# Row maxima of attention scores from 64-row products of two heads on the two row halves of TensorE's array, in place of a 128-row product for each head

## The chip, the core and the metric

The kernel runs on one core of a Trainium2 chip. The time is device microseconds (us) of one execution. The engines are named as the profile names them: PE is TensorE (matrix products; PEld its weight loads), DVE is VectorE, ACT is ScalarE, POOL is GpSimd, SP issues the DMAs. PSUM is the memory that PE writes its products to; it is used here as eight banks of 128 partitions x 512 float32.

## What is computed

Cross-attention of 2 batches, 512 queries, 1024 keys, model width 256, 16 heads of 64, then a projection, a residual and a layer norm, all in float32. Cut to what matters:

```
qh = (q @ W_qs).reshape(B, Lq, N_HEAD, K_DIM)      # q is x, 2 x 512 x 256
kh = (k @ W_ks).reshape(B, k.shape[1], N_HEAD, K_DIM)   # k and v are ctx, 2 x 1024 x 256
vh = (v @ W_vs).reshape(B, v.shape[1], N_HEAD, V_DIM)
attn = jnp.einsum('bqhd,bkhd->bhqk', qh, kh) / temperature      # sqrt(64)
attn = jax.nn.softmax(attn, axis=-1)
out = jnp.einsum('bhqk,bkhd->bqhd', attn, vh).reshape(B, Lq, N_HEAD * V_DIM)
out = out @ fc_w + fc_b
x = out + residual
return (x - mu) * jax.lax.rsqrt(var + LN_EPS) * ln_g + ln_b
```

The maximum that softmax subtracts from a row of scores need not be exact: it only keeps the exponentials in range, since the same number stands in the numerator and in the sum.

## The kernel before

**Numbers in two parts.** A float32 operand is split into a high part, rounded to the type fp32r, and a low part, the rest. A product is then hi by hi, plus lo by hi, plus hi by lo. fp32r products of 512 columns are single instructions; those on plain float32 (`times_v`, `denominators`) are two instructions each.

**Phases.** The work is cut into 16 phases, one for each pair of heads and batch, and run as a software pipeline by `run_phases`: phase n takes the scores and exponentials of pair n (`attend`), the projections, the row maxima and the turning of V for pair n + 1 (`prepare`), and the product with V, the division and the output projection for pair n - 1 (`finish`). Ahead of phase 0 stands one that only prepares (`ph.first`, n = -1), behind phase 15 one that only finishes. Phase 0 prepares and attends but finishes nothing, phases 1 to 14 do all three, phase 15 prepares nothing. The order on each engine is written out by hand in its `phase` function, and semaphores tie the engines together. PE's is the longest.

**Operands of the scores.** For each head `qa` holds the high part of q (already scaled) twice, in rows 0 to 63 and again in rows 64 to 127; `ka` holds the high part of k in rows 0 to 63 and its low part in rows 64 to 127. So one product of all 128 rows (L404 in `scores`) gives hi x hi + hi x lo. The second product (L406) has 65 rows: low part of q by high part of k (`qb`, `kb`), and a row that adds the negated maximum.

**The sweep.** The maxima for pair n + 1 are taken ahead, in `sweep_piece` (L370): 16 pieces a phase, each a 128-row product of 128 queries by 512 keys of one head, first all eight of head 0 and then those of head 1, in turn into the two PSUM banks `sweep[0]` and `sweep[1]`. Piece i waits until DVE has reduced piece i - 2 (`piece_done`), so that one bank is filled while the other is read. DVE reduces each piece to one column (`pieces_max`, L710) and, after eight, takes the smaller of the negated halves (`negmax`, L714). `max_row` (L390) turns such columns into a row of PSUM by four transposes, and ACT keeps it in `qb` (`keep_row`, L585). `scores(0)` of a phase waits for the row of head 0, `scores(8)` for the row of head 1. `max_row(0)` stands on PE after `scores(12)`, when four pieces of head 1 are still to come; `max_row(1)` stands in the next phase.

**Where pieces stand on PE.** They stand between the other steps from `scores(6)` on: around `times_v` (L419: for two heads, two instructions each, with outputs on partitions 0 to 63 and 64 to 127, so that each uses half of the columns of the array), around `turn_v` (L358, transposes of V) and `project_v` (L315). In the phase that only prepares they stand one after another. `project_out` (L450) ends a phase and waits for DVE's low part of the heads (`heads_lo`, L736), which stands between pieces on DVE.

Of the kernel before, what the change touches and what calls it, by code (L numbers as in the profile page):

```python
# [20 lines left out]
F32 = mybir.dt.float32  # L21
F32R = mybir.dt.float32r
ALU = mybir.AluOpType
ACT = mybir.ActivationFunctionType
AX = mybir.AxisListType

P = 128
B, LQ, LK, D = 2, 512, 1024, 256
HEADS, DH = 16, 64
# [3 lines left out]
QT = LQ // P  # L33
KT = LK // P
KH = LK // 512
CHUNKS = 2 * KT
SWEEPS = 2 * QT * KH
SCALE = float(DH) ** -0.5
EPS = 1e-5
PRODUCTS = ((0, 0), (0, 1), (1, 0))  # L40
# [32 lines left out]
def build(nc, x, ctx_in, W_qs, W_ks, W_vs, fc_w, fc_b, ln_g, ln_b, out):  # L73
    stack = ExitStack()
    with stack:
# [218 lines left out]
        def _(eng):  # L294
# [25 lines left out]
            def phase(ph):  # L320
# [38 lines left out]
                                                   vT[:, half * 512 + i * P:half * 512 + (i + 1) * P], ident[:, :])  # L359
                    last.then_inc(vback_done, 1)  # L360

                def sweep_piece(i):
                    if not ph.prepare:
                        return
                    head, qt, half = i // (KH * QT), i // KH % QT, i % KH
                    if i == 0:
                        eng.wait_ge(qk_lo, 6 * nxt + 6)
                    if not (ph.first and i < 2):
                        eng.wait_ge(piece_done, SWEEPS * nxt + i - 1)
                    nc.tensor.matmul(sweep[half][:, :], qa[other][:, head, qt * P:(qt + 1) * P],  # L370
                                     ka[other][:, head, half * 512:(half + 1) * 512],
                                     start=True, stop=True).then_inc(sweep_done, 1)

                def max_row(head):

                    if (head == 0 and not ph.prepare) or (head == 1 and not ph.attend):
                        return
                    if head == 0:
                        eng.wait_ge(max_done, 2 * nxt + 1)
                        if ph.attend:  # L380
                            eng.wait_ge(row_kept, 2 * n + 2)
                    else:
                        eng.wait_ge(max_done, 2 * n + 2)
                        if ph.finish:
                            eng.wait_ge(recip_done, n)
                        else:
                            eng.wait_ge(row_kept, 2 * n + 1)
                    for qt in range(QT):
                        column = negmax[:, head, qt:qt + 1]
                        last = nc.tensor.transpose(row[0:DH + 1, qt * P:(qt + 1) * P],  # L390
                                                   column.broadcast_to([P, DH + 1]),
                                                   ident[:, :])
                    last.then_inc(row_done, 1)
# [60 lines left out]
                if ph.first:  # L454
                    project_q()
                    project_k(0)
                    project_k(1)
                    project_v(0)
                    project_v(1)
                    eng.wait_ge(kb_ones, 2)  # L460
                    for i in range(SWEEPS):
                        sweep_piece(i)
                        if i == 5:
                            turn_v(0)
                        if i == 7:
                            turn_v(1)
                        if i == 11:
                            max_row(0)
                    return
                scores(0)  # L470
                scores(1)
# [11 lines left out]
                scores(5)  # L483
                project_v(0)
                scores(6)
                sweep_piece(0)
                sweep_piece(1)
                times_v(3)
                if not ph.attend:
                    denominators()  # L490
                sweep_piece(2)
                scores(7)
                max_row(1)
                sweep_piece(3)
                project_v(1)
                sweep_piece(4)
                scores(8)
                times_v(4)
                sweep_piece(5)
                scores(9)  # L500
                sweep_piece(6)
                times_v(5)
                sweep_piece(7)
                scores(10)
                sweep_piece(8)
                times_v(6)
                sweep_piece(9)
                scores(11)
                sweep_piece(10)
                times_v(7)  # L510
                sweep_piece(11)
                scores(12)
                max_row(0)
                sweep_piece(12)
                turn_v(0)
                scores(13)
                sweep_piece(13)
                turn_v(1)
                sweep_piece(14)
                scores(14)  # L520
                sweep_piece(15)
                scores(15)
                project_out(0)
                project_out(1)

            run_phases(eng, phase)
# [2 lines left out]
        def _(eng):  # L529
# [12 lines left out]
            def phase(ph):  # L542
# [3 lines left out]
                def hi_parts(group, head):  # L546

                    if not ph.prepare:
                        return
                    if head == 0:  # L550
                        eng.wait_ge(qk_done, 3 * nxt + group + 1)
                    src = aux[group % 2][head * DH:(head + 1) * DH, :]
                    if group == 0:
                        nc.scalar.activation(qa[other][0:DH, head, :], src, ACT.Copy, scale=SCALE)  # L554
                        nc.scalar.activation(qa[other][DH:P, head, :], src, ACT.Copy, scale=SCALE).then_inc(qk_hi, 1)  # L555
                    else:
                        at = (group - 1) * 512
                        nc.scalar.activation(ka[other][0:DH, head, at:at + 512], src, ACT.Copy)  # L558
                        nc.scalar.activation(kb[other][0:DH, head, at:at + 512], src, ACT.Copy).then_inc(qk_hi, 1)  # L559

                def keep_vT(half):
# [18 lines left out]
                def keep_row(head):  # L580
                    if (head == 0 and not ph.prepare) or (head == 1 and not ph.attend):
                        return
                    s = other if head == 0 else me
                    eng.wait_ge(row_done, 2 * nxt + 1 if head == 0 else 2 * n + 2)
                    nc.scalar.activation(qb[s][DH:DH + 1, head, :], row[DH:DH + 1, :], ACT.Copy).then_inc(row_kept, 1)  # L585
# [48 lines left out]
                keep_vT(1)  # L634
                for c in range(8, 13):
                    exps(c)
                keep_row(0)
                heads_hi()
                keep_v(0)
                exps(13)  # L640
                keep_v(1)
                exps(14)
                exps(15)
                if ph.last_attend:
                    deviation(0)

# [4 lines left out]
        def _(eng):  # L651
# [33 lines left out]
            def phase(ph):  # L685
# [3 lines left out]
                def lo_parts(group, head):  # L689
                    if not ph.prepare:  # L690
                        return
                    eng.wait_ge(qk_hi, 6 * nxt + 2 * group + head + 1)
                    src = aux[group % 2][head * DH:(head + 1) * DH, :]
                    if group == 0:
                        nc.vector.scalar_tensor_tensor(qb[other][0:DH, head, :], src, SCALE,  # L695
                                                       qa[other][0:DH, head, :].bitcast(F32),
                                                       ALU.mult, ALU.subtract).then_inc(qk_lo, 1)
                    else:
                        at = (group - 1) * 512
                        nc.vector.tensor_tensor(ka[other][DH:P, head, at:at + 512], src,  # L700
                                                ka[other][0:DH, head, at:at + 512].bitcast(F32),
                                                ALU.subtract).then_inc(qk_lo, 1)

                def pieces_max(first, end):
                    if not ph.prepare:
                        return
                    for i in range(first, end):
                        head, qt, half = i // (KH * QT), i // KH % QT, i % KH
                        eng.wait_ge(sweep_done, SWEEPS * nxt + i + 1)
                        nc.vector.tensor_reduce(piece_max[:, head, half, qt:qt + 1], sweep[half][:, :], AX.X,  # L710
                                                ALU.max, negate=True).then_inc(piece_done, 1)
                        if i % (KH * QT) == KH * QT - 1:
                            eng.wait_ge(piece_done, SWEEPS * nxt + i + 1)
                            nc.vector.tensor_tensor(negmax[:, head, :], piece_max[:, head, 0, :],  # L714
                                                    piece_max[:, head, 1, :], ALU.min).then_inc(max_done, 1)

                def reciprocals():
                    if not ph.finish:
# [36 lines left out]
                for group in range(3):  # L755
# [1 line left out]
                        reciprocals()  # L757
                    lo_parts(group, 0)
                    lo_parts(group, 1)
                pieces_max(0, 11)  # L760
                normalise()
                pieces_max(11, 13)
                heads_lo()
                pieces_max(13, 16)
                if not ph.attend:
                    scale_rows(0)
                add_y(0)
# [30 lines left out]
```

## Time and profile before

| | |
|---|---|
| runs shown | 572.24, 572.59, 573.06 us |
| median | 572.59 us |
| profiled execution, first to last instruction | 569.7 us |
| what lies around that span, by the median | 2.9 us |
| PE busy | 533.6 us, 94% |
| DVE busy | 377.8 us, 66% |
| ACT busy | 324.9 us, 57% |
| POOL busy | 324.6 us, 57% |
| matmuls of the sweep | 256, 16 in each of 16 preparing phases |

Of the profiled execution the profile gives the span; its own device time is taken as that span and the 2.9 us around it. A timeline row has the start of an instruction (or of a run of equal ones, with its count) and its length. A matmul's modelled length is longer than the distance to the next one's start, since consecutive matmuls overlap; what a matmul costs PE is the distance from start to start. Where a weight load could not be made ahead, it starts together with its matmul and the matmul's length grows. Line numbers are those of the kernel before.

### The profile page before, as it was taken

The page shows a single profiled execution, that of the slowest core. Times are in us where ns is not written, and L with a number is a line of the kernel's source. Part 1 is how long each engine was busy: PE and PEld are TensorE (multiplying, and loading weights), DVE is VectorE, ACT ScalarE, POOL GpSimd, SP SyncE. Part 2 cuts the span into 40 slices and gives each one's busy share as a digit, 9 for nine tenths or more (in the row PEclk, how much of TensorE's full clock was granted, in tenths as well). Part 3 has the DMA queues.
Part 4 walks back from the last instruction along what each step waited for, and adds up shares of the span by engine and source line. Part 5 has one row for each costly group of instructions (what it writes and reads, how often), then busy time and mean ns, then how long its engine had stood idle before and what let it go on. Part 6 is the DMA issues. An engine that isn't in the chain of part 4 may idle for free.

```text
span 569.7 us, 7811 instructions
## 1 busy us (share of the span) xinstructions
PE 533.6 (94%) x2320; PEld 306.5 (54%) x2320; DVE 377.8 (66%) x512; ACT 324.9 (57%) x576; POOL 324.6 (57%) x288
## 2 busy tenths in 40 slices
PE   4688999999999999999999999999999999999991
PEld 4555555555565655556565555556555555655331
DVE  5476577667667776766667766666776676677267
ACT  4638665757466474737557473755747474665430
POOL 2306856466556754476565655576564765556740
PEclk9899999999999999999999999999999999999997
DMA  8000000001000010001000010000000000000002
GB/s 274 21 1 1 12 26 0 1 1 37 1 1 0 0 37 0 0 0 37 0 0 0 0 37 0 0 0 21 16 0 0 0 28 0 0 2 0 1 0 74
DMA packets 12381, 8.95 MB, mean 16 GB/s; under 512 B 720, under 2 KB 12368, under 8 KB 12368
## 3 DMA queue, kind: packets, MB, share of 16 engines
q1 hardware_dynamic: 12368, 8.78, 5.0%
q8 instruction: 7, 0.11, 0.1%
q14 instruction: 6, 0.05, 0.0%
HBM read 7.73 MB, written 1.05 MB: 15 GB/s over the span
## 4 chain that ended last, share of the span: by engine, by line
PE 80%; DVE 8%; ACT 7%; issue 2%; DMA 2%; SPq 1%; DVEq 0%; ACTq 0%
PE heads L419 22%; PE aux L315 20%; PE sweep L370 11%; PE st L404 10%; PE st L406 9%; DVE piece_max L710 4%; PE aux L450 4%; PE row L433 3%; ACT o_hi L606 2%; ACT probs L598 2%; DMA probs<-in_ctx 2%; ACT qb L585 1%; PE row L390 1%; DVE o_lo L736 1%; DVE o_norm L723 1%
## 5 line engine op out<-in xcount | busy, mean ns | idle before, releaser
L280 POOL TENSOR_TENSOR ksum<-ksum,probs 128x512 f32<-128x512 f32 x192 | 246.3, 1283 | 152.1 <-ACT probs L598 144.9
L598 ACT ACTIVATE probs<-st 128x512 f32<-128x512 f32 x256 | 149.7, 598 | 149.7 <-PE st L406 146.7
L710 DVE TENSOR_REDUCE piece_max<-sweep 128x1 f32<-128x512 f32 x256 | 172.7, 688 | 80.8 <-PE sweep L370 80.1
L419 PE MATMUL heads<-probs,v 128*64 128x512 f32 x512 | 136.7, 616 | 0.0
L370 PE MATMUL sweep<-ka,qa 128*128 128x512 f32 x256 | 112.7, 450 | 8.0 <-DVE piece_max L710 7.0
L404 PE MATMUL st<-qa,ka 128*128 128x512 f32 x256 | 106.7, 417 | 2.4 <-ACT probs L598 1.5
L406 PE MATMUL st<-qb,kb 65*128 65x512 f32 x256 | 101.2, 395 | 0.0
L370 PEld LDWEIGHTS sweep<-ka,qa 128*128 128x128 f32 x256 | 48.2, 188 | 81.3 <-DVE piece_max L710 71.6
L280 POOL TENSOR_TENSOR ksum<-probs 128x512 f32<-128x512 f32 x32 | 41.0, 1281 | 59.6 <-ACT probs L598 59.6
L404 PEld LDWEIGHTS st<-qa,ka 128*128 128x128 f32 x256 | 48.3, 189 | 38.5 <-issue 23.2
L695 DVE SCALAR_TENSOR_TENSOR qb<-aux,qa 64x512 fp32r<-64x512 f32 x32 | 22.0, 687 | 64.3 <-ACT qa L555 64.3
L723 DVE RECIPROCAL o_norm<-row 128x512 f32<-128x512 f32 x16 | 53.7, 3357 | 4.8 <-PE row L433 4.3
L406 PEld LDWEIGHTS st<-qb,kb 65*128 65x128 f32 x256 | 48.3, 189 | 7.9
L419 PEld LDWEIGHTS heads<-probs,v 128*64 128x64 f32 x512 | 25.9, 135 | 47.8 <-issue 47.6
L700 DVE TENSOR_TENSOR ka<-aux,ka 64x512 fp32r<-64x512 f32 x64 | 44.1, 689 | 6.3 <-ACT kb L559 4.5
L315 PE MATMUL aux<-cT_hi,w_hi 128*128 128x512 f32 x128 | 43.5, 421 | 3.4 <-DVE qb L695 2.0
L558 ACT ACTIVATE ka<-aux 64x512 fp32r<-64x512 f32 x64 | 37.8, 590 | 6.5 <-PE aux L315 5.7
L315 PE MATMUL aux<-cT_lo,w_hi 128*128 128x512 f32 x128 | 40.5, 397 | 0.0
L315 PE MATMUL aux<-cT_hi,w_lo 128*128 128x512 f32 x128 | 39.9, 392 | 0.0
L554 ACT ACTIVATE qa<-aux 64x512 fp32r<-64x512 f32 x32 | 19.0, 594 | 32.2 <-PE aux L315 31.8
L559 ACT ACTIVATE kb<-aux 64x512 fp32r<-64x512 f32 x64 | 37.2, 581 | 0.0
L315 PEld LDWEIGHTS aux<-cT_hi,w_hi 128*128 128x128 f32 x128 | 21.9, 191 | 22.3 <-issue 13.1
(69 smaller groups left out, 521.6 us busy)
## 6 DMA issues: line engine op xcount, KB each, us to landing
probs<-in_ctx SPq DMA_DIRECT2D x4, 512.0 KB, 8.0
w_raw<-in_L_xattn_W_qs SPq DMA_DIRECT2D x8, 128.0 KB, 2.1
w_raw<-in_L_xattn_W_ks SPq DMA_DIRECT2D x8, 128.0 KB, 2.3
w_raw<-in_L_xattn_W_vs SPq DMA_DIRECT2D x8, 128.0 KB, 2.3
y<-in_x SPq DMA_DIRECT2D x2, 512.0 KB, 5.1
wo_raw<-in_L_xattn_fc_w SPq DMA_DIRECT2D x8, 128.0 KB, 2.0
out<-y SPq DMA_DIRECT2D x4, 256.0 KB, 2.2
probs<-in_L_xattn_fc_b SPq DMA_DIRECT2D x1, 128.0 KB, 6.4
```

Source lines behind the costliest of these rows:

```text
L280: eng.tensor_tensor(ksum[ph.batch][:, head, :], left, probs[ph.batch][:, head, kt, :], ALU.add).then_inc(ksum_done, 1)
L315: last = nc.tensor.matmul(out_ap, w[a][:, which, c, :], acts[b][:, c, columns], start=(i == 0 and c == 0), stop=(i == len(PRODUCTS) - 1 an ...
L370: nc.tensor.matmul(sweep[half][:, :], qa[other][:, head, qt * P:(qt + 1) * P], ka[other][:, head, half * 512:(half + 1) * 512], start=True ...
L404: nc.tensor.matmul(st[c % 2][:, :], ka[me][:, head, keys], qa[me][:, head, :], start=True, stop=False)
L406: nc.tensor.matmul(st[c % 2][:, :], kb[me][0:DH + 1, head, keys], qb[me][0:DH + 1, head, :], start=False, stop=True).then_inc(st_done, 1)
L419: last = nc.tensor.matmul(heads[half, :], v[other][:, kt, half], probs[other][:, head, kt, :], start=(kt == 0), stop=(kt == KT - 1))
L558: nc.scalar.activation(ka[other][0:DH, head, at:at + 512], src, ACT.Copy)
L559: nc.scalar.activation(kb[other][0:DH, head, at:at + 512], src, ACT.Copy).then_inc(qk_hi, 1)
L598: nc.scalar.activation(probs[me][:, head, kt, :], st[c % 2][:, :], ACT.Exp).then_inc(exp_done, 1)
L700: nc.vector.tensor_tensor(ka[other][DH:P, head, at:at + 512], src, ka[other][0:DH, head, at:at + 512].bitcast(F32), ALU.subtract).then_inc ...
L710: nc.vector.tensor_reduce(piece_max[:, head, half, qt:qt + 1], sweep[half][:, :], AX.X, ALU.max, negate=True).then_inc(piece_done, 1)
L723: nc.vector.reciprocal(o_norm[:, :], row[:, :]).then_inc(recip_done, 1)
```

## The change

- `sweep_piece` becomes `sweep_pair`: eight pairs a phase in place of 16 pieces. A pair is two products of 64 rows, head 0 on rows 0 to 63 into `sweep[0]` and head 1 on rows 64 to 127 into `sweep[1]`, for the same 128 queries and 512 keys. Only the high part of q by the high part of k enters.
- For head 1 `ka` changes its halves: the high part stands in rows 64 to 127 and the low part in rows 0 to 63. `qa` holds the high part of q in both halves, so `scores` are as before.
- A pair waits until both reductions of the pair before are done; each pair writes both banks.
- DVE makes the same 16 reductions in the order of the pairs. The two `negmax` operations become one, behind the last reduction, so `max_row(0)` moves behind all pairs: behind `project_out(0)` in a phase, behind the eighth pair in the phase that only prepares. ACT's `keep_row(0)` moves behind `exps(15)`.
- Pairs stand before `times_v`, none behind it.

The diff, cut to its core:

```diff
-SWEEPS = 2 * QT * KH
+SWEEPS = QT * KH
...
-                def sweep_piece(i):
+                def sweep_pair(i):
...
-                    head, qt, half = i // (KH * QT), i // KH % QT, i % KH
+                    qt, half = divmod(i, KH)
                     if i == 0:
                         eng.wait_ge(qk_lo, 6 * nxt + 6)
-                    if not (ph.first and i < 2):
-                        eng.wait_ge(piece_done, SWEEPS * nxt + i - 1)
-                    nc.tensor.matmul(sweep[half][:, :], qa[other][:, head, qt * P:(qt + 1) * P],
-                                     ka[other][:, head, half * 512:(half + 1) * 512],
-                                     start=True, stop=True).then_inc(sweep_done, 1)
+                    if not (ph.first and i == 0):
+                        eng.wait_ge(piece_done, 2 * (SWEEPS * nxt + i))
+                    for head in range(2):
+                        rows = slice(head * DH, (head + 1) * DH)
+                        last = nc.tensor.matmul(sweep[head][:, :], qa[other][rows, head, qt * P:(qt + 1) * P],
+                                                ka[other][rows, head, half * 512:(half + 1) * 512],
+                                                start=True, stop=True)
+                    last.then_inc(sweep_done, 1)
...
                 scores(6)
-                sweep_piece(0)
-                sweep_piece(1)
+                sweep_pair(0)
                 times_v(3)
...
-                keep_row(0)
                 heads_hi()
                 keep_v(0)
                 exps(13)
                 keep_v(1)
                 exps(14)
                 exps(15)
+                keep_row(0)
...
+                        for head in range(2):
+                            nc.vector.tensor_reduce(piece_max[:, head, half, qt:qt + 1], sweep[head][:, :], AX.X,
+                                                    ALU.max, negate=True).then_inc(piece_done, 1)
+                    if end == SWEEPS:
+                        eng.wait_ge(piece_done, 2 * SWEEPS * (nxt + 1))
+                        nc.vector.tensor_tensor(negmax[:, :, :], piece_max[:, :, 0, :],
+                                                piece_max[:, :, 1, :], ALU.min).then_inc(max_done, 2)
```

PE in the phase that only prepares, from the first sweep to the first scores of phase 0. Before:

```order
L370 MATMUL sweep<-ka,qa 128x512 x6
L358 MATMUL aux<-ident,vT 128x128 x4
L370 MATMUL sweep<-ka,qa 128x512 x2
L358 MATMUL aux<-ident,vT 128x128 x4
L370 MATMUL sweep<-ka,qa 128x512 x4
L390 MATMUL row<-ident,negmax 65x128 x4
L370 MATMUL sweep<-ka,qa 128x512 x4
L404 MATMUL st<-qa,ka 128x512
L406 MATMUL st<-qb,kb 128x512
```

and changed:

```order
L373 MATMUL sweep<-ka,qa 128x512 x6
L358 MATMUL aux<-ident,vT 128x128 x4
L373 MATMUL sweep<-ka,qa 128x512 x2
L358 MATMUL aux<-ident,vT 128x128 x4
L373 MATMUL sweep<-ka,qa 128x512 x8
L394 MATMUL row<-ident,negmax 65x128 x4
L408 MATMUL st<-qa,ka 128x512
L410 MATMUL st<-qb,kb 128x512
```

`max_row(0)` (L390, now L394) stood behind 12 of the 16 products and stands behind all of them.

PE in the middle of phase 1, between one `times_v` (`heads`) and `turn_v` (`aux<-ident,vT`). Before:

```order
L419 MATMUL heads<-probs,v 64x512 x2
L370 MATMUL sweep<-ka,qa 128x512
L404 MATMUL st<-qa,ka 128x512
L406 MATMUL st<-qb,kb 128x512
L370 MATMUL sweep<-ka,qa 128x512
L419 MATMUL heads<-probs,v 64x512 x2
L370 MATMUL sweep<-ka,qa 128x512
L404 MATMUL st<-qa,ka 128x512
L406 MATMUL st<-qb,kb 128x512
```

and changed:

```order
L408 MATMUL st<-qa,ka 128x512
L410 MATMUL st<-qb,kb 128x512
L373 MATMUL sweep<-ka,qa 128x512 x2
L423 MATMUL heads<-probs,v 64x512 x2
L408 MATMUL st<-qa,ka 128x512
L410 MATMUL st<-qb,kb 128x512
L373 MATMUL sweep<-ka,qa 128x512 x2
```

Single sweeps on both sides of `heads` became a pair on one side, and `max_row(0)` is gone from here.

PE at the end of phase 1, around the second `turn_v` and on to `project_out` (`aux<-wo,o`). Before:

```order
L370 MATMUL sweep<-ka,qa 128x512
L358 MATMUL aux<-ident,vT 128x128 x4
L370 MATMUL sweep<-ka,qa 128x512
L404 MATMUL st<-qa,ka 128x512
L406 MATMUL st<-qb,kb 128x512
L370 MATMUL sweep<-ka,qa 128x512
L404 MATMUL st<-qa,ka 128x512
L406 MATMUL st<-qb,kb 128x512
L450 MATMUL aux<-wo_hi,o_hi 128x256
L450 MATMUL aux<-wo_lo,o_hi 128x256
```

Changed, the last rows of `project_out(0)` and what follows up to the first scores of the loop:

```order
L454 MATMUL aux<-wo_hi,o_lo 128x256
L394 MATMUL row<-ident,negmax 65x128 x4
L454 MATMUL aux<-wo_hi,o_hi 128x256
L454 MATMUL aux<-wo_lo,o_hi 128x256
L454 MATMUL aux<-wo_hi,o_lo 128x256
L454 MATMUL aux<-wo_hi,o_hi 128x256
L454 MATMUL aux<-wo_lo,o_hi 128x256
L454 MATMUL aux<-wo_hi,o_lo 128x256
L65 UNCONDITIONAL_BRANCH
L65 ISA
L406 ISA
L408 MATMUL st<-qa,ka 128x512
```

`max_row(0)` now stands between the two halves of `project_out`, six matmuls ahead of the scores that need its row (the sequencer's `ISA` and branch rows aside).

DVE at the end of phase 1. Before:

```order
L710 TENSOR_REDUCE piece_max<-sweep 128x1 x8
L714 TENSOR_TENSOR negmax<-piece_max 128x4
L710 TENSOR_REDUCE piece_max<-sweep 128x1 x3
L730 TENSOR_TENSOR o_norm<-heads,o_norm 128x512
L710 TENSOR_REDUCE piece_max<-sweep 128x1 x2
L736 TENSOR_TENSOR o_lo<-o_norm,o_hi 128x512
L710 TENSOR_REDUCE piece_max<-sweep 128x1 x3
L714 TENSOR_TENSOR negmax<-piece_max 128x4
L746 TENSOR_TENSOR y<-aux,y 128x512 x2
```

and changed:

```order
L708 TENSOR_REDUCE piece_max<-sweep 128x1 x12
L728 TENSOR_TENSOR o_norm<-heads,o_norm 128x512
L708 TENSOR_REDUCE piece_max<-sweep 128x1 x2
L734 TENSOR_TENSOR o_lo<-o_norm,o_hi 128x512
L708 TENSOR_REDUCE piece_max<-sweep 128x1 x2
L712 TENSOR_TENSOR negmax<-piece_max 128x8
L744 TENSOR_TENSOR y<-aux,y 128x512 x2
```

One `negmax` for both heads stands behind the last reduction.

## Rows read from the trace of the kernel before

**Rows 1.** The page, parts 1 and 2: busy time of the engines; TensorE's granted clock, 40 slices

```profile
PE 533.6 (94%) x2320; PEld 306.5 (54%) x2320; DVE 377.8 (66%) x512; ACT 324.9 (57%) x576; POOL 324.6 (57%) x288
...
PEclk9899999999999999999999999999999999999997
```

**Rows 2.** The page, part 4: the chain that ended last, by line

```profile
PE heads L419 22%; PE aux L315 20%; PE sweep L370 11%; PE st L404 10%; PE st L406 9%; DVE piece_max L710 4%; PE aux L450 4%; PE row L433 3%; ACT o_hi L606 2%; ACT probs L598 2%; DMA probs<-in_ctx 2%; ACT qb L585 1%; PE row L390 1%; DVE o_lo L736 1%; DVE o_norm L723 1%
```

**Rows 3.** Groups of instructions: line engine op out<-in xcount | busy us, mean ns | idle before

```profile
L710 DVE TENSOR_REDUCE piece_max<-sweep 128x1 f32<-128x512 f32 x256 | 172.7, 688 | 80.8 <-PE sweep L370 80.1
...
L419 PE MATMUL heads<-probs,v 128*64 128x512 f32 x512 | 136.7, 616 | 0.0
L370 PE MATMUL sweep<-ka,qa 128*128 128x512 f32 x256 | 112.7, 450 | 8.0 <-DVE piece_max L710 7.0
```

**Rows 4.** Timeline, PE, one cycle of a middle phase: start us, us, line op

```profile
315.62 1.08 PE L419 MATMUL heads<-probs,v 128*64 128x512 f32 x4
316.62 0.50 PE L370 MATMUL sweep<-ka,qa 128*128 128x512 f32 x1
316.96 0.39 PE L404 MATMUL st<-qa,ka 128*128 128x512 f32 x1
...
317.43 0.40 PE L370 MATMUL sweep<-ka,qa 128*128 128x512 f32 x1
317.76 1.08 PE L419 MATMUL heads<-probs,v 128*64 128x512 f32 x4
```

**Rows 5.** Timeline, PE, start of the same phase

```profile
294.56 0.39 PE L404 MATMUL st<-qa,ka 128*128 128x512 f32 x1
```

**Rows 6.** Timeline, PE, end of the same phase

```profile
321.71 0.60 PE L390 MATMUL row<-ident,negmax 128*65 128x128 f32 x4
322.07 0.48 PE L370 MATMUL sweep<-ka,qa 128*128 128x512 f32 x1
...
324.43 0.39 PE L406 MATMUL st<-qb,kb 65*128 65x512 f32 x1
325.16 0.50 PE L370 MATMUL sweep<-ka,qa 128*128 128x512 f32 x1 [0.34 <-DVE piece_max L710]
...
325.96 0.28 PE L450 MATMUL aux<-wo_hi,o_hi 128*128 128x256 f32 x1
...
327.39 0.39 PE L404 MATMUL st<-qa,ka 128*128 128x512 f32 x1
```

**Rows 7.** Timeline, DVE, the same phase

```profile
317.16 0.69 DVE L710 TENSOR_REDUCE piece_max<-sweep 128x1 f32<-128x512 f32 x1 [0.75 <-PE sweep L370]
...
324.43 1.96 DVE L710 TENSOR_REDUCE piece_max<-sweep 128x1 f32<-128x512 f32 x3
```

**Rows 8.** Timeline, ACT, the row of maxima kept in the same phase

```profile
322.54 0.59 ACT L585 ACTIVATE qb<-row 1x512 fp32r<-1x512 f32 x1
```

**Rows 9.** Timeline, PE: first sweep of all; first scores of phase 0

```profile
28.98 0.62 PE L370 MATMUL sweep<-ka,qa 128*128 128x512 f32 x2
...
38.92 0.40 PE L404 MATMUL st<-qa,ka 128*128 128x512 f32 x1
```

**Rows 10.** Timeline, DVE, the phase that only prepares

```profile
29.41 5.15 DVE L710 TENSOR_REDUCE piece_max<-sweep 128x1 f32<-128x512 f32 x8 [1.98 <-PE sweep L370]
...
39.84 0.16 DVE L714 TENSOR_TENSOR negmax<-piece_max 128x4 f32<-128x4 f32 x1
```

**Rows 11.** Timeline, PE: first sweep in phase 0; first scores of phase 1

```profile
50.49 0.63 PE L370 MATMUL sweep<-ka,qa 128*128 128x512 f32 x2
...
64.41 0.47 PE L404 MATMUL st<-qa,ka 128*128 128x512 f32 x1
```

**Rows 12.** Windows near the start: us, busy (x), then PEclk, DMA share, GB/s

```profile
core 0: us, PE busy (x) PEld busy (x) DVE busy (x) ACT busy (x) POOL busy (x), PEclk, DMA share, GB/s
14.40:17.80 3.40, 1.69 (x11) 1.40 (x12) 2.57 (x5) 1.41 (x3) 2.55 (x4) 1.00 0.28 73
17.80:21.20 3.40, 3.40 (x10) 2.66 (x9) 0.34 (x1) 1.53 (x3) 2.99 (x5) 0.50 0.00 0
```

More of the change, by code:

```diff
@@ L461, in phase @@
                     for i in range(SWEEPS):
-                        sweep_piece(i)
-                        if i == 5:
+                        sweep_pair(i)
+                        if i == 2:
                             turn_v(0)
-                        if i == 7:
+                        if i == 3:
                             turn_v(1)
-                        if i == 11:
-                            max_row(0)
+                    max_row(0)
                     return
@@ L490, in phase @@
                     denominators()
-                sweep_piece(2)
                 scores(7)
+                sweep_pair(1)
                 max_row(1)
-                sweep_piece(3)
                 project_v(1)
-                sweep_piece(4)
                 scores(8)
+                sweep_pair(2)
                 times_v(4)
-                sweep_piece(5)
                 scores(9)
-                sweep_piece(6)
+                sweep_pair(3)
                 times_v(5)
-                sweep_piece(7)
                 scores(10)
-                sweep_piece(8)
+                sweep_pair(4)
                 times_v(6)
-                sweep_piece(9)
                 scores(11)
-                sweep_piece(10)
+                sweep_pair(5)
                 times_v(7)
-                sweep_piece(11)
                 scores(12)
-                max_row(0)
-                sweep_piece(12)
+                sweep_pair(6)
                 turn_v(0)
                 scores(13)
-                sweep_piece(13)
                 turn_v(1)
-                sweep_piece(14)
+                sweep_pair(7)
                 scores(14)
-                sweep_piece(15)
                 scores(15)
                 project_out(0)
+                max_row(0)
                 project_out(1)
@@ L557, in hi_parts @@
                         at = (group - 1) * 512
-                        nc.scalar.activation(ka[other][0:DH, head, at:at + 512], src, ACT.Copy)
+                        nc.scalar.activation(ka[other][head * DH:(head + 1) * DH, head, at:at + 512], src, ACT.Copy)
                         nc.scalar.activation(kb[other][0:DH, head, at:at + 512], src, ACT.Copy).then_inc(qk_hi, 1)
@@ L699, in lo_parts @@
                         at = (group - 1) * 512
-                        nc.vector.tensor_tensor(ka[other][DH:P, head, at:at + 512], src,
-                                                ka[other][0:DH, head, at:at + 512].bitcast(F32),
+                        hi = slice(head * DH, (head + 1) * DH)
+                        lo = slice((1 - head) * DH, (2 - head) * DH)
+                        nc.vector.tensor_tensor(ka[other][lo, head, at:at + 512], src,
+                                                ka[other][hi, head, at:at + 512].bitcast(F32),
                                                 ALU.subtract).then_inc(qk_lo, 1)
@@ L707, in pieces_max @@
                     for i in range(first, end):
-                        head, qt, half = i // (KH * QT), i // KH % QT, i % KH
+                        qt, half = divmod(i, KH)
                         eng.wait_ge(sweep_done, SWEEPS * nxt + i + 1)
[L710 to L715, printed above, removed]
+                        for head in range(2):
[5 more added lines that the diff above has]
+                                                piece_max[:, :, 1, :], ALU.min).then_inc(max_done, 2)
                 def reciprocals():
@@ L759, in phase @@
                     lo_parts(group, 1)
-                pieces_max(0, 11)
+                pieces_max(0, 6)
                 normalise()
-                pieces_max(11, 13)
+                pieces_max(6, 7)
                 heads_lo()
-                pieces_max(13, 16)
+                pieces_max(7, 8)
                 if not ph.attend:
```

## The prediction

> **What bounds the kernel now.** I read the page first. PE is busy 94% of the span and its granted clock is near full almost throughout [rows 1]. DVE has some 190 us to spare. The chain of waits says the same by line: nearly all of it is PE, with 11% on the sweep; the reductions hold 4% and ACT's row of maxima (L585) 1% [rows 2]. So PE's cycle decides, and next to it the few places where PE waits for DVE. The sweep's 256 matmuls are busy 112.7 us [rows 3], but that adds modelled lengths that overlap other work. What they cost has to be read from start to start in the timeline.
>
> **What a sweep costs.** In a cycle of the middle, st to st to sweep takes 0.47 us for two steps, so a full-array matmul of 512 columns in a stream costs 0.235 us [rows 4]. Sixteen are 3.76 us a phase, 60 us in 16 phases. That is half of the busy time given for them. If two heads share the array, at most 30 us is to be had.
>
> **What a change of array shape costs.** `times_v` uses the two column halves, and its neighbours show what entering and leaving such a shape costs. The step from a sweep to `heads` is 0.33 us, 0.10 more than in a stream; the first sweep behind `heads` is followed after 0.34 us, 0.11 more, and its length is 0.50 instead of 0.40: its weight load could not be made ahead [rows 4]. The same rows show that halves do overlap: 512 instructions of mean 616 ns are busy 136.7 us, less than half of 315 us [rows 3]. I call the two prices the drain (0.10) and the exposed load (0.10).
>
> **One pair.** No row of this trace shows products on row halves. The lower bound is one matmul with nothing around it, 0.235 us for both heads. The upper bound is drain, exposed load, and two matmuls one after another with a second exposed load: 0.10 + 0.10 + 0.235 + 0.235 + 0.10 = 0.77. I take drain + load + one matmul = 0.43 us, since the nearest row is the column halves, which overlap and pay both. The Trainium skill (TensorE: Matmul & The Clock Gate, Part 3: Packing small matmuls) has matmuls on different row groups start about 4 ns apart, the span being one matmul's; by it alone a pair is 0.24 us and the time is that of the first rival. It also says (TensorEngine Tiling (Array Packing), Key Properties) that going from one tiling mode to another drains TensorE; by that rule, with which this trace's 0.10 agrees for column halves, my sum stands.
>
> **PE's work in a full phase (phases 1 to 14).** Eight pairs at 0.43 are 3.44 us. Five stand directly before `times_v`, whose own drain and whose follower's exposed load were paid before as well. The other three (before `max_row(1)`, `turn_v(0)` and `scores(14)`) must also be left: 3 x 0.20 = 0.60. Together 4.04 against 3.76. Some 0.08 comes back where a sweep behind `turn_v` had its load exposed anyway. Work: **+0.2 us a phase**. Pairing saves 1.9 us of streaming and spends it on shapes.
>
> **Waits in a full phase.** In the cycle: a pair is ready for DVE 0.54 us after its start (316.62 to 317.16 [rows 4, 7]); two reductions at 0.65 (three in 1.96 [rows 7]) make 1.30, and the step from DVE's end to PE's start is 0.08 (324.43 + 0.65 to 325.16 [rows 6, 7]). That is 1.92 us from pair to pair, against PE's 1.00 + 0.34 + 0.235 + 0.43 + 0.10 = 2.10 (before 2.14 [rows 4]). The cover is 0.18 us, so no wait. Goes: the last sweep of the phase starts 0.73 us behind its forerunner, 0.50 more than a stream, held by the reductions that `heads_lo` had pushed back [rows 6, 7]; pair 7 stands where DVE has just caught up. Comes: `scores(0)` waits for a row that was ready long before. From the start of `max_row(0)` it needs 0.60 (transposes [rows 6]) + 0.03 + 0.59 (ACT [rows 8]) + 0.08 = 1.30 us, and PE has 0.36 (321.71 to 322.07) + 0.08 + 0.72 (half of 325.96 to 327.39 [rows 6]) = 1.16 to do. Wait and exposed load: +0.24. The reductions and `negmax` end about when `project_out(0)` does, so that cover is thin too. Sum: +0.2 - 0.50 + 0.24 = -0.06, over 14 phases **-0.8 us**; a phase of 32.83 us (294.56 to 327.39 [rows 5, 6]) stays as it is, to about 0.5 us either way.
>
> **The phase that only prepares.** Here PE does little and DVE sets the pace. Before, two banks kept it fed: 8 reductions in 5.15 us [rows 10], and `scores(0)` followed at 38.92, ahead of DVE's end at 40.0, since head 0's row needed only the first eight pieces [rows 9, 10]. Now both banks fill and empty together: 1.92 us for two pieces, and the row needs all 16. From 28.98 + 0.10: seven cycles (13.44), 0.54, 1.30, `negmax` 0.19, 0.08 and the 1.30 of the row end at 45.9. **+7.0 us**, all on the path.
>
> **Phase 0** has no `times_v` for cover. Its first pair starts at 50.6 [rows 11], the second 1.92 later; then `max_row(1)`, `project_v(1)` and `scores(8)` take some 2.9 us (their places in a full phase, less `times_v`); five more pairs 9.6; then 0.54 + 1.30 + 0.27 (`negmax` and the step to PE) + 1.30 (the row). Nothing of that is hidden, since only `scores(14)` and `scores(15)` stand beside it. Phase 1 starts at 68.4 in place of 64.41 [rows 11]. **+4.0 us**.
>
> **The clock.** From 14.40 to 17.80 PE was busy 1.69 us with 11 matmuls, and then the clock stood at 0.50 (1.2 of 2.4 GHz) for 3.4 us, where 10 matmuls filled the time [rows 12]. In the new first phase PE is busy some 0.6 us out of 1.92. I expect the lower level there for part of it and into phase 0: six to eight pairs at about 0.3 us more, and up to 3.4 us of dense work at 0.43 for 0.235 a matmul, 1.5 us. Bounds 0 and 4; I take **+2.5**.
>
> **Sum.** 7.0 + 4.0 + 2.5 - 0.8 = +12.7. The profiled execution is 569.7 + 2.9 around it = 572.6, the median. Forecast **585 us**, its own range 578 to 592 (each full phase 0.5 either way is 7 us).
>
> **Rivals.**
> 1. *No shape change to pay* (faster). If products on row halves neither drain the array nor expose a load, a full phase has 8 x 0.20 + 3 x 0.20 - 0.1 = 2.1 us less of PE work than in my sum; then DVE binds, with `normalise` between its reductions, at pair 7 and at the row, some 0.5 us, leaving -1.6 a phase, -22 us, and -1.6 us in the first two phases: 561 us. The place is the step st to sweep; the point from which it decides is 0.9 us saved a phase, as 14 x 0.9 repays the first two phases and the clock. For it: the 65-row product is one of the two steps in 0.47 us and costs nothing extra [rows 4]. Against it: 64 columns pay at every `times_v` [rows 4]. Chance 0.17.
> 2. *Overlap, but the two weight loads go one after the other*: +0.11 a pair, 0.11 x 8 x 16 = 14: 599 us. Chance 0.10.
> 3. *The change does not do what it says*: the two products run one after the other, +0.235 x 8 x 16 = 30: 615 us. Against it, the overlap of column halves [rows 3]. Chance 0.12.
> 4. *Cheaper than I think at both ends*: the clock holds and a drain is partly hidden; 14 phases at -0.8 and +10.8 gives 572, between faster and same. Chance 0.06.
>
> The forecast's own chance is 0.55.
>
> **The numbers.** The range leaves out most of the third rival and a few slower mishaps, and the fast tail of the first: 560 to 604. A measurement of this kernel tells 0.2% (1.1 us) from no change. Faster: first rival and most of the fourth, 0.20. Same: 0.03. Slower: the rest, 0.77.
>
> **What would show it.** Right: two L373 starts a few ns apart; st to pair 0.33 us and pair to `heads` 0.43; no wait on the pairs in the middle; pairs every 1.92 us in the first phase, with scores at about 46 us; phase 1 starting near 70; a full phase of 32.8; L585 releasing `scores(0)`. Wrong: starts 0.11 or 0.235 us apart; a step st to pair of 0.235 us; a phase period below 32; full clock through the first phase.

## The result and the profile after

The changed kernel takes 609.08 us (median of 4 runs, 607.92 to 609.57), the kernel before 572.41 us beside it: a ratio of 1.0637, 95% interval 1.0621 to 1.0653, or 36.7 us more. The forecast was 585 us, in a range of 560 to 604. The sign was right; the time lies outside the range, and the added time is three times the forecast's.

The page of the changed kernel: busy time, the granted clock in 40 slices, and the chain that ended last by engine and by line. They answer to [rows 1, 2].

```profile
PE 550.4 (91%) x2320; PEld 289.7 (48%) x2320; DVE 367.8 (61%) x496; ACT 323.8 (53%) x576; POOL 326.8 (54%) x288
...
PEclk9866859999999999999999999999999999999997
...
PE 77%; DVE 15%; ACT 3%; issue 2%; DMA 2%; SPq 1%; DVEq 0%
PE heads L423 21%; PE aux L315 19%; PE st L408 12%; PE sweep L373 9%; PE st L410 8%; DVE piece_max L708 8%; PE row L394 3%; DVE negmax L712 3%; PE row L437 3%; DVE o_lo L734 2%; PE aux L454 2%; DMA probs<-in_ctx 2%; DVE o_norm L721 1%; ACT ka L553 1%; ACT kb L554 1%
```

PE is still the bound, but its share of the span fell from 94% to 91% and the clock shows 6, 6, 8 and 5 tenths in the third to sixth slices. In the chain DVE has 15% (8% before), with a line that was not in it: `negmax`, 3%. The groups, which answer to [rows 3], with the one for `negmax`:

```profile
L373 PE MATMUL sweep<-ka,qa 64*128 64x512 f32 x256 | 66.1, 512 | 11.2 <-DVE piece_max L708 11.2
...
L712 DVE TENSOR_TENSOR negmax<-piece_max 128x8 f32<-128x8 f32 x16 | 17.5, 1091 | 2.1 <-DVE piece_max L708 0.5
```

**The pair is what was forecast.** Its 256 products have a mean of 512 ns and are busy 66.1 us, half of 131: two overlap. One cycle of a full phase, which answers to [rows 4]:

```profile
345.15 0.40 PE L410 MATMUL st<-qb,kb 65*128 65x512 f32 x1
345.48 0.50 PE L373 MATMUL sweep<-ka,qa 64*128 64x512 f32 x2
345.91 1.08 PE L423 MATMUL heads<-probs,v 128*64 128x512 f32 x4
346.92 0.50 PE L408 MATMUL st<-qa,ka 128*128 128x512 f32 x1
347.26 0.39 PE L410 MATMUL st<-qb,kb 65*128 65x512 f32 x1
347.58 0.51 PE L373 MATMUL sweep<-ka,qa 64*128 64x512 f32 x2
```

From the 65-row product to the pair is 0.33 us, from the pair to `heads` 0.43, from the first product behind `heads` (346.92) to its successor 0.34, and a cycle is 345.48 to 347.58 = 2.10 us. These are the drain, the exposed load, the pair and the cycle of the forecast, to 0.01 us.

**The end of a full phase is not.** PE, from the last product of `project_out(0)` to the first scores of the next phase, which answers to [rows 6]:

```profile
355.78 0.28 PE L454 MATMUL aux<-wo_hi,o_lo 128*128 128x256 f32 x1
357.05 0.65 PE L394 MATMUL row<-ident,negmax 128*65 128x128 f32 x4 [0.99 <-DVE negmax L712]
...
358.14 0.28 PE L454 MATMUL aux<-wo_hi,o_lo 128*128 128x256 f32 x1
358.46 0.49 PE L408 MATMUL st<-qa,ka 128*128 128x512 f32 x1
```

`max_row(0)` starts 1.27 us behind a product that takes 0.12, and the bracket names `negmax`. Another 0.32 us pass from the last product to the scores, which wait for the row (ACT starts to keep it at 357.74 and takes 0.59 us). The phase is 324.50 to 358.46 = 33.96 us long, 1.13 more than before; the forecast was 0.06 less. DVE and then POOL at that place:

```profile
354.40 1.28 DVE L708 TENSOR_REDUCE piece_max<-sweep 128x1 f32<-128x512 f32 x2
355.78 1.22 DVE L712 TENSOR_TENSOR negmax<-piece_max 128x8 f32<-128x8 f32 x1
```

```profile
354.16 4.17 POOL L280 TENSOR_TENSOR ksum<-ksum,probs 128x512 f32<-128x512 f32 x3 [0.23 <-ACT probs L593]
...
355.71 1.26 POOL L280 TENSOR_TENSOR ksum<-ksum,probs 128x512 f32<-128x512 f32 x1
```

(The second row is the middle one of the three sums, read by itself.) The reductions end about when `project_out(0)` does, as worked out. Then an operation on 128 x 8 elements takes 1.22 us. It lies within three sums of POOL in a row: it starts just behind the start of the middle one and ends with it (357.00 and 356.97). The same kind of instruction in the kernel before, its group (count | busy, mean ns) and one at the end of a phase:

```profile
L714 DVE TENSOR_TENSOR negmax<-piece_max 128x4 f32<-128x4 f32 x32 | 25.5, 796 | 1.1
```

```profile
326.42 1.30 DVE L714 TENSOR_TENSOR negmax<-piece_max 128x4 f32<-128x4 f32 x1
```

So the row was there to be read: 0.16 us in the phase that only prepares [rows 10], where POOL has no sums, and 0.80 us in the mean over all. PE did not wait for it then; the change put PE behind it.

**The first two phases.** PE in them, which answers to [rows 9, 11], and then windows over the same stretch (busy, PEclk):

```profile
29.79 0.51 PE L373 MATMUL sweep<-ka,qa 64*128 64x512 f32 x2
31.68 0.50 PE L373 MATMUL sweep<-ka,qa 64*128 64x512 f32 x2 [1.39 <-DVE piece_max L708]
...
44.16 0.80 PE L373 MATMUL sweep<-ka,qa 64*128 64x512 f32 x2 [1.39 <-DVE piece_max L708]
46.62 1.12 PE L394 MATMUL row<-ident,negmax 128*65 128x128 f32 x4 [1.66 <-DVE negmax L712]
48.41 0.80 PE L408 MATMUL st<-qa,ka 128*128 128x512 f32 x1 [0.68 <-ACT qb L580]
...
82.97 1.12 PE L394 MATMUL row<-ident,negmax 128*65 128x128 f32 x4
84.77 0.80 PE L408 MATMUL st<-qa,ka 128*128 128x512 f32 x1 [0.68 <-ACT qb L580]
```

```profile
core 0: us, PE busy (x) PEld busy (x) DVE busy (x) ACT busy (x) POOL busy (x), PEclk, DMA share, GB/s
28.00:34.70 6.70, 3.73 (x16) 2.02 (x16) 3.32 (x6) 0.70 (x2) 0.00 (x0) 0.98 0.01 2
34.70:55.20 20.50, 12.97 (x36) 8.20 (x36) 7.98 (x14) 5.04 (x9) 1.28 (x1) 0.51 0.00 0
55.20:65.40 10.20, 7.92 (x31) 4.70 (x30) 4.96 (x8) 8.45 (x16) 5.77 (x6) 0.99 0.00 1
65.40:75.60 10.20, 8.04 (x27) 4.74 (x26) 5.24 (x9) 3.47 (x6) 8.09 (x8) 0.83 0.00 0
75.60:89.30 13.70, 12.57 (x34) 6.61 (x33) 3.73 (x7) 5.37 (x9) 7.85 (x8) 0.51 0.08 24
```

The second pair starts 1.89 us after the first (forecast 1.92), but by 34.7 us the clock has fallen to half, the pairs are 2.18 us apart, and the dense work behind 48.41 starts at the low level too. It falls again in part of 65.4 to 75.6 and for 75.6 to 89.3. Phase 1 starts at 84.77 in place of 64.41 [rows 11]: 20.4 us later, where the forecast had 13.5.

### The profile page after: what moved, and what is told of

The parts are those of the page before. It is cut to its first block, busy times and chain, and to the rows that moved or that the text cites. A ratio compares the mean times of both kernels' runs of the same rounds, so it can differ in the third digit from the quotient of the medians.

```text
span 607.7 us, 7721 instructions
## 1 busy us (share of the span) xinstructions
PE 550.4 (91%) x2320; PEld 289.7 (48%) x2320; DVE 367.8 (61%) x496; ACT 323.8 (53%) x576; POOL 326.8 (54%) x288
## 4 chain that ended last, share of the span: by engine, by line
PE 77%; DVE 15%; ACT 3%; issue 2%; DMA 2%; SPq 1%; DVEq 0%
PE heads L423 21%; PE aux L315 19%; PE st L408 12%; PE sweep L373 9%; PE st L410 8%; DVE piece_max L708 8%; PE row L394 3%; DVE negmax L712 3%; PE row L437 3%; DVE o_lo L734 2%; PE aux L454 2%; DMA probs<-in_ctx 2%; DVE o_norm L721 1%; ACT ka L553 1%; ACT kb L554 1%
## 5 line engine op out<-in xcount | busy, mean ns | idle before, releaser
L708 DVE TENSOR_REDUCE piece_max<-sweep 128x1 f32<-128x512 f32 x256 | 164.8, 685 | 103.6 <-PE sweep L373 102.4
L593 ACT ACTIVATE probs<-st 128x512 f32<-128x512 f32 x256 | 147.9, 596 | 145.5 <-PE st L410 144.4
L408 PE MATMUL st<-qa,ka 128*128 128x512 f32 x256 | 119.8, 468 | 4.8 <-ACT qb L580 2.2
L410 PE MATMUL st<-qb,kb 65*128 65x512 f32 x256 | 103.2, 403 | 0.0
L373 PE MATMUL sweep<-ka,qa 64*128 64x512 f32 x256 | 66.1, 512 | 11.2 <-DVE piece_max L708 11.2
L410 PEld LDWEIGHTS st<-qb,kb 65*128 65x128 f32 x256 | 49.6, 194 | 4.2
L373 PEld LDWEIGHTS sweep<-ka,qa 64*128 64x128 f32 x256 | 24.5, 188 | 56.2 <-DVE piece_max L708 44.5
L315 PE MATMUL aux<-cT_hi,w_hi 128*128 128x512 f32 x128 | 45.7, 439 | 3.0 <-DVE qb L690 1.5
L580 ACT ACTIVATE qb<-row 1x512 fp32r<-1x512 f32 x32 | 18.8, 588 | 42.3 <-PE row L394 42.3
```

The costliest lines, as they stand in the source:

```text
L315: last = nc.tensor.matmul(out_ap, w[a][:, which, c, :], acts[b][:, c, columns], start=(i == 0 and c == 0), stop=(i == len(PRODUCTS) - 1 an ...
L373: last = nc.tensor.matmul(sweep[head][:, :], qa[other][rows, head, qt * P:(qt + 1) * P], ka[other][rows, head, half * 512:(half + 1) * 512 ...
L408: nc.tensor.matmul(st[c % 2][:, :], ka[me][:, head, keys], qa[me][:, head, :], start=True, stop=False)
L410: nc.tensor.matmul(st[c % 2][:, :], kb[me][0:DH + 1, head, keys], qb[me][0:DH + 1, head, :], start=False, stop=True).then_inc(st_done, 1)
L593: nc.scalar.activation(probs[me][:, head, kt, :], st[c % 2][:, :], ACT.Exp).then_inc(exp_done, 1)
```

## The experiments

Three things were to be told apart: what `negmax` waits for and costs, what the clock costs, and whether pairing gives anything.

**one_source** makes `negmax` from one operand:

```diff
-nc.vector.tensor_tensor(negmax[:, :, :], piece_max[:, :, 0, :], piece_max[:, :, 1, :], ALU.min)
+nc.vector.tensor_reduce(negmax[:, :, :], piece_max[:, :, :, :].rearrange("p e h q -> p e q h"), AX.X, ALU.min)
```

> The changed kernel, with negmax made by one tensor_reduce over piece_max (one operand) in place of a tensor_tensor of its two halves (two operands). Theory A (negmax's 1.2 us in a full phase is a wait of an instruction with two SBUF operands for POOL's running sum): it falls under 0.3 us, PE waits 1.0 us less for max_row(0), the phase goes from 33.96 to 32.9 us and the time to 593 to 596 us. Theory B (it comes from its own wait for the last reduction, or the DVE is simply late): the length stays near 1.2 us and the time within 2 us of 609.

Measured: 593.47 us, ratio 1.0381 (1.0363 to 1.0398), 15.6 us under the changed kernel. DVE's low part of the heads and `negmax`, and PE's `max_row(0)` and next scores:

```profile
L734 DVE TENSOR_TENSOR o_lo<-o_norm,o_hi 128x512 fp32r<-128x512 f32 x16 | 15.1, 946 | 1.8 <-ACT o_hi L601 1.8
...
L712 DVE TENSOR_REDUCE negmax<-piece_max 128x8 f32<-128x16 f32 x16 | 2.7, 171 | 2.2 <-DVE piece_max L708 0.5
```

```profile
314.11 0.65 PE L394 MATMUL row<-ident,negmax 128*65 128x128 f32 x4
...
315.51 0.49 PE L408 MATMUL st<-qa,ka 128*128 128x512 f32 x1
```

`negmax` fell from 1091 to 171 ns and the phase to 32.92 us (315.51 to 348.43). This is what theory A expected. DVE's `o_lo`, still with two operands, stays at 946 ns.

**pool_short** asks whether POOL is the other party. It cuts the running sums to 16 of 512 columns from the third key tile on, so the kernel leaves out most of softmax's denominators:

```diff
+if kt > 1:
+    left = left[:, 0:16]
+wide = slice(0, LQ) if kt == 1 else slice(0, 16)
-eng.tensor_tensor(ksum[ph.batch][:, head, :], left, probs[ph.batch][:, head, kt, :], ALU.add)
+eng.tensor_tensor(ksum[ph.batch][:, head, wide], left, probs[ph.batch][:, head, kt, wide], ALU.add)
```

> The changed kernel, with POOL's running sums over the keys taken from 16 of 512 columns from the third key tile on: most of the softmax denominators is left out. Theory A (DVE instructions with two SBUF operands are held while POOL runs its 1.28 us sums): negmax 0.17 us, o_lo 0.7 us in place of 0.95, time 592 to 596 us. Theory B: negmax stays near 1.2 us, time within 3 us of 609.

Measured: 592.18 us in one run. The same two groups, with `negmax` still of two operands:

```profile
L737 DVE TENSOR_TENSOR o_lo<-o_norm,o_hi 128x512 fp32r<-128x512 f32 x16 | 10.9, 682 | 1.8 <-ACT o_hi L604 1.8
...
L715 DVE TENSOR_TENSOR negmax<-piece_max 128x8 f32<-128x8 f32 x16 | 2.7, 168 | 2.1 <-DVE piece_max L711 0.5
```

168 ns, and `o_lo` 682 in place of 945. Either remedy takes some 16 us away (15.6 and 16.9, the second from a single run), so the length is a wait of a two-operand DVE instruction for POOL's sum, shown from both sides. The Trainium skill (SBUF — State Buffer, Who interferes with whom) has this as a rule: a DVE instruction with two SBUF inputs and a GpSimd instruction that reads SBUF share a read port, and the later one is blocked until the first is done, while `tensor_reduce` never contends on trn2. The traces agree: `negmax` with two operands ended with POOL's sum (357.00 and 356.97), and as a `tensor_reduce` it took 171 ns.

**pe_filled** puts matmuls that nobody reads into the bank `heads` where PE idles in the first two phases:

```diff
+def keep_busy(count):
+    for _ in range(count):
+        nc.tensor.matmul(heads[:, :], qa[other][:, 0, 0:P], ka[other][:, 0, 0:512], start=True, stop=True)
...
 sweep_pair(i)
+keep_busy(2 if i in (2, 3) else 4)
...
+if not ph.finish:
+    keep_busy(2)
 sweep_pair(1)
```

The last three lines stand in phase 0 ahead of pairs 1 and 3 to 6; two more fillers stand behind `max_row(0)` of the phase that only prepares.

> The changed kernel, with idle PE filled by matmuls nobody reads (into the bank heads, free there): two or four behind each pair of the phase that only prepares, two behind its max_row(0), and two ahead of pairs 1, 3, 4, 5, 6 in phase 0. Theory (the clock at half level over 37 of the first 89 us costs 9 to 11 us): granted clock 1.00 from 21 us on, phase 1 starts at 74 to 77 us in place of 84.8, time 598 to 601 us. Rival (the low clock costs the 2.5 us that the prediction took, since PE mostly waits there): 606 to 608 us, or more where the fillers push pairs back.

Measured: 600.23 us, ratio 1.0496 (1.0479 to 1.0514), 8.9 us under the changed kernel. The windows of its first phases, and the first scores of phases 0 and 1:

```profile
28.00:45.00 17.00, 14.48 (x58) 7.95 (x58) 10.50 (x18) 1.90 (x4) 0.00 (x0) 1.00 0.00 1
34.70:55.20 20.50, 16.77 (x69) 10.27 (x68) 10.06 (x17) 8.79 (x16) 2.70 (x3) 1.00 0.00 0
60.00:77.00 17.00, 13.75 (x61) 8.10 (x60) 10.17 (x16) 7.41 (x14) 14.55 (x13) 1.00 0.01 1
```

```profile
46.50 0.50 PE L412 MATMUL st<-qa,ka 128*128 128x512 f32 x1 [0.21 <-ACT qb L596]
...
77.27 0.51 PE L412 MATMUL st<-qa,ka 128*128 128x512 f32 x1 [0.68 <-ACT qb L596]
```

The clock is full in all three (a last low stretch of some 3.4 us still lies between 78 and 82 us), and phase 1 starts at 77.27 in place of 84.77. So doing more work made the kernel faster, and the low clock had cost some 9 us, rather more than less, since fillers take time too and a low stretch is left. The start was expected at 74 to 77; the fillers of phase 0 and `negmax`, which waits there as well, account for the rest only by argument.

**full_rows** takes the pairing away and leaves its order, waits and banks:

```diff
-rows = slice(head * DH, (head + 1) * DH)
+rows = slice(0, P)
```

> The changed kernel with its order, waits and banks, but each product of a pair on all 128 rows (hi x hi + hi x lo) in place of 64. Theory (halving the streamed columns is spent on shapes: a pair on row halves costs 0.43 us plus 0.20 to leave where no times_v follows, two full products 0.47 us and nothing else): PE's work in a full phase the same to 0.3 us, the phase 33.9 us, time 605 to 613 us. Rival (row halves save 0.24 us a pair and more, and the loss lies elsewhere): the phase over 35 us, time over 630 us.

Measured: 614.64 us, ratio 1.0754 (1.0736 to 1.0772). Its cycle on PE:

```profile
345.45 0.39 PE L410 MATMUL st<-qb,kb 65*128 65x512 f32 x1
345.68 0.62 PE L373 MATMUL sweep<-ka,qa 128*128 128x512 f32 x2
346.23 1.08 PE L423 MATMUL heads<-probs,v 128*64 128x512 f32 x4
...
347.82 0.63 PE L373 MATMUL sweep<-ka,qa 128*128 128x512 f32 x2
```

No drain (0.23 us to the pair), but 0.55 to `heads`; a cycle of 2.14 us against 2.10, and a full phase of 34.07 (326.95 to 361.02) against 33.96. The theory's 605 to 613 missed by 1.6 us: pairing gives about 0.1 us a full phase, 1.5 us in all, and 1.2 us from the first pair to phase 1 (29.55 to 85.72, against 29.79 to 84.77). That is the 2.9 us between the two profiled spans (610.6 and 607.7); the rest of the 5.6 us between the medians is not explained. The rival, 630 us and more, is refuted: 128 pairs on row halves are worth some 3 to 6 us here, not 30.

**four_banks** gives the phase that only prepares its second set of banks back, with the waits and DVE's reductions to match:

```diff
+banks = st if ph.first and i % 2 else sweep
-last = nc.tensor.matmul(sweep[head][:, :], qa[other][rows, head, qt * P:(qt + 1) * P],
+last = nc.tensor.matmul(banks[head][:, :], qa[other][rows, head, qt * P:(qt + 1) * P],
```

> The changed kernel, with odd pairs of the phase that only prepares written to the banks st, free there, so that one pair is filled while the other is reduced. Theory (with two banks a pair and its two reductions follow one another, 1.9 us a pair at full clock and 2.2 at half, where DVE alone needs 1.3): pairs every 1.3 us, the first scores of phase 0 at 42 to 43 us in place of 48.4, time 601 to 604 us. Rival (the phase is held by something else than the banks, as the turning of v or the row): first scores after 46 us, time over 606 us.

Measured: 599.64 us, ratio 1.0484 (1.0445 to 1.0523). PE at the first pair and at the first scores of phase 0:

```profile
28.01 0.50 PE L376 MATMUL sweep<-ka,qa 64*128 64x512 f32 x2
...
40.60 0.80 PE L411 MATMUL st<-qa,ka 128*128 128x512 f32 x1 [0.68 <-ACT qb L583]
```

The first scores stand earlier than expected, and the time is 1.4 us under the expected range. From the first pair to them it is 12.6 us, where one set of banks took 18.6. So the banks were what held the phase, and 6.0 of the 9.4 us gained lie in it. Another 2.0 lie in phase 0, from its first scores to those of phase 1 (34.35 us, to 74.95, against 36.36). The first pair itself came 1.8 us earlier than in the changed kernel's trace; nothing in the edit explains that. The clock fell here too: it stood at 0.50 from 34 to 42 us and again from 66 to 78.

**all_repairs** joins one_source, four_banks and the fillers.

> The changed kernel with negmax from one operand (one_source), odd pairs of the first phase in the banks st (four_banks), and fillers on idle PE in the first two phases (as pe_filled, but one or two behind a pair). If negmax (15.6 us), the clock (8.9 us) and the banks (5 us) add up: 609.1 - 29.5 = 579 to 582 us, still slower than the kernel before, with phase 1 starting near 72 us in place of 64.4 and full phases of 32.9 us. If they overlap (the banks give less once the clock is held): 582 to 586 us.

Measured: 580.41 us, ratio 1.0131 (1.0105 to 1.0156). Pairs at the start and the first scores of phase 0, where `heads` rows between them are fillers:

```profile
29.06 0.51 PE L376 MATMUL sweep<-ka,qa 64*128 64x512 f32 x2
...
30.16 0.50 PE L376 MATMUL st<-ka,qa 64*128 64x512 f32 x2
...
40.94 0.58 PE L415 MATMUL st<-qa,ka 128*128 128x512 f32 x1 [0.21 <-ACT qb L599]
```

The eight pairs start 1.1 to 1.25 us apart, and the scores stand at 40.94. It gives 28.7 us back where the three single runs sum to 33.9. The difference is in the banks: with the clock held, the first pair to the first scores takes 11.9 us with four banks and 16.7 with two (pe_filled), so the banks give 4.8 us there, not 9.4. With 4.8 the sum is 29.3, and the time lies within the 579 to 582 us expected for causes that add up. With the three causes treated (a low stretch of some 3.4 us is left between 38 and 46 us) the pairing kernel is still 1.3% slower than the kernel before.

**lo_later** and **lo_later_one_source** are the kernel before, with the wait that [rows 6, 7] show at its last sweep treated in DVE's order:

```diff
-pieces_max(11, 13)
+pieces_max(11, 14)
 heads_lo()
-pieces_max(13, 16)
+pieces_max(14, 16)
```

> The kernel before, with heads_lo on DVE behind piece 13 in place of ahead of it. Theory (the last sweep of each full phase waits 0.4 us and loads 0.1 us exposed, since heads_lo pushes the reduction of piece 13 back): that wait goes in 14 phases, the phase 32.83 to 32.3 us, time 565 to 567 us. Rival (the wait turns into one of project_out for the low part): time 570 to 573 us.

> lo_later, with both negmax operations as a tensor_reduce of one operand. They take 0.80 us in the mean there, up to 1.30, and stand on no chain by the profile. Theory (cover hides them): time as lo_later to 1 us. Rival (the first one, between the reductions of pieces 7 and 8, holds a sweep now and then): 1 to 4 us faster than lo_later.

Measured: lo_later 565.22 us, ratio 0.9868 (0.9851 to 0.9884); lo_later_one_source 565.30 us with the same ratio and interval. PE at the last sweep of a phase of lo_later, and DVE there:

```profile
289.56 0.39 PE L406 MATMUL st<-qb,kb 65*128 65x512 f32 x1
289.79 0.39 PE L370 MATMUL sweep<-ka,qa 128*128 128x512 f32 x1
...
292.07 0.40 PE L404 MATMUL st<-qa,ka 128*128 128x512 f32 x1
```

```profile
288.85 0.69 DVE L710 TENSOR_REDUCE piece_max<-sweep 128x1 f32<-128x512 f32 x1 [0.45 <-PE sweep L370]
289.46 0.68 DVE L736 TENSOR_TENSOR o_lo<-o_norm,o_hi 128x512 fp32r<-128x512 f32 x1
```

The last sweep (289.79) follows in the stream, the reduction of piece 13 (288.85) stands ahead of `o_lo` (289.46), and the phase is 292.07 to 324.49 = 32.42 us, 0.41 less. In 14 phases that is 5.7 of the 7.5 us by which the medians differ (565.22 and 572.74); the rest is not explained. `negmax` in its one-operand form changes nothing here: off the path, its length costs nothing.

## Why the prediction was wrong

Step by step, as it was put:

- **One pair at 0.43 us, PE's work, the cycle of 2.10 us**: right, to 0.01 us in the timeline. full_rows shows that pairing's saving is spent on shapes. Rivals 1 (no shape price), 2 (loads one after another) and 3 (no overlap) are refuted by the same rows: 0.33, 0.43, and 66.1 us busy for 256 x 512 ns. Rival 4 (the clock holds) is refuted by the windows.
- **"The reductions and `negmax` end about when `project_out(0)` does, so that cover is thin too"**: this step failed. The reductions did; `negmax` was priced with its 0.16 us of the preparing phase [rows 10], where POOL does nothing, and set into a place where POOL's sums run one after another. It takes 1.2 us. The forecast's -0.8 us for 14 phases is +15.8 (14 x 1.13). Of this, one_source gives 15.6 back, which includes the one in phase 0. The range held no bound for it either, though the group's mean of 0.80 us was in the trace.
- **The other terms of a full phase, +0.2, -0.50 and +0.24**: near in sum. With `negmax` at 0.17 us (one_source) the phase is 32.92 us, where these terms give 32.77.
- **Phase that only prepares, +7.0**: right. With the clock held (pe_filled), the first pair to the first scores takes 29.79 to 46.50 = 16.7 us, against 9.9 before [rows 9]: +6.8.
- **Phase 0, +4.0**: nearly right; at held clock 46.50 to 77.27 = 30.8 us, against 25.5: +5.3, with `negmax`'s 1 us in it.
- **The clock, +2.5 with bounds 0 and 4**: the mechanism was right, the term mis-sized: 8.9 us. I took one low stretch of some 17 us. There were three, 37 us in all: the forecast looked for none in phase 0 beyond the end of the first, but PE waits for DVE before its pairs there too (0.72 us each ahead of those at 70.98, 72.86 and 74.75), and the last one reaches into the dense start of phase 1 (0.51 in 75.6 to 89.3).

The sum with measured terms: 15.6 + 8.9 leave 12.2 of the 36.7 us, where the forecast's other terms give 11.0 for the two first phases, and the full phases of one_source give 14 x 0.09 = 1.3. How far banks and clock overlap is read from four traces of the phase that only prepares, where POOL has no sums and either form of `negmax` takes 0.17 us: from the first pair to the first scores, two banks against four cost 18.6 - 12.6 = 6.0 us with the clock as it fell and 16.7 - 11.9 = 4.8 with the clock held. Open is how the 2.0 us that four_banks gains in phase 0 come about, where both kernels use the same banks.

## What to carry to other kernels

When a change puts an engine behind a small instruction, take that instruction's length from the place where it will stand, next to the same neighbours; a group whose mean is five times its shortest member, as this one's, may have a wait inside its length. Halving the streamed columns by sharing the array is worth its saving less two changes of shape, so by these prices it would pay only where several such products stand together; no run here tried that. A second buffer that is given up costs most where no other work covers it. Giving it back did not hold the clock (four_banks); only work on PE did (pe_filled). The wait worth removing was one that the order of DVE's queue made, for two moved numbers.

## What the runs showed of the hardware

- A DVE `tensor_tensor` of 128 x 8 elements with both operands in SBUF took 0.17 us alone and 1.2 us beside POOL's sums of 1.28 us, ending with the sum that ran when it started; one of 128 x 512 took 0.68 and 0.95. A `tensor_reduce` of the same data took 0.17 us beside them.
- With a pair (two overlapping matmuls) every 1.89 us the granted clock fell to half (1.2 of 2.4 GHz) by 34.7 us and stayed there to some 55 us, through 6 us of dense matmuls from 48.41 on. Two or four fillers a pair kept it at 1.00.
- Two fp32r products of 64 rows on the two row halves overlapped fully; entering and leaving that shape cost 0.10 us of drain and 0.10 us of exposed weight load each, as for the column halves.
